# A chunked attention with feed-forward on 8 cores: P's transposes and AV three half steps behind the scores, and a new order inside the half step

**Trace summary.** The page is one execution under the profiler, slowest core; times in us unless marked ns, Lnnn a source line. Parts: engine busy times, 40 slices in busy tenths (PEclk is TensorE's granted clock), DMA queues, the critical chain, the costliest instruction groups (busy, mean ns, idle before and its releaser), DMA issues.

```text
span 828.3 us, 13576 instructions; the slowest of 8 cores (824.1 to 828.3 us)
## 1 busy us (share of the span) xinstructions
PE 778.8 (94%) x4332; PEld 357.8 (43%) x4332; DVE 328.8 (40%) x626; ACT 341.4 (41%) x880; POOL 214.4 (26%) x397
## 2 busy tenths in 40 slices
PE   4888889999999999689999999999999999999996
PEld 0444344444444444334444444444444444444443
DVE  2445545666666656724514450015420035200333
ACT  5276666666666666542232113320033400233210
POOL 8034476556655565642000000000000000000000
PEclk9999999999999999989999999999999999999999
DMA  9995587558755545979591211001210011200021
GB/s 137 176 170 116 103 124 117 97 100 130 130 102 98 106 60 102 253 231 167 170 308 55 90 62 40 1 1 63 90 51 1 1 52 60 93 1 1 19 84 51
DMA packets 29044, 78.96 MB, mean 95 GB/s; under 512 B 3632, under 2 KB 3952, under 8 KB 27824
## 3 DMA queue, kind: packets, MB, share of 16 engines
q0 software_dynamic: 14976, 29.37, 25.7%
q1 hardware_dynamic: 13856, 48.68, 18.4%
q10 hardware_dynamic: 144, 0.05, 0.0%
HBM read 90.47 MB, written 30.41 MB: 146 GB/s over the span
## 4 chain that ended last, share of the span: by engine, by line
PE 88%; DVE 5%; ACT 3%; issue 3%; DMA 1%; DVEq 0%; POOL 0%; SPq 0%; ACTq 0%; POOLq 0%
PE b_ps L401 40%; PE sc_ps L401 28%; PE av_ps L401 8%; PE tr_ps L401 7%; PE tr_ps L521 3%; ACT pex L773 2%; DVE nm L832 2%; DVE xring L900 1%; PE tr_ps L418 1%; DMA lamq<-llo 1%; DVE xres L900 1%; ACT vtok L801 0%; ACT vtok L797 0%; DVE pts L840 0%; ACT h L675 0%
## 5 line engine op out<-in xcount | busy, mean ns | idle before, releaser
L401 PE MATMUL sc_ps<-x1T,w1r 128*128 128x512 bf16 x768 | 169.2, 380 | 0.0
L768 ACT ACTIVATE hT<-sc_ps,cst_sb 128x512 bf16<-128x512 f32 x128 | 87.7, 687 | 176.7 <-PE sc_ps L401 176.6
L358 POOL TENSOR_SCALAR pex<-pex,rr 128x256 bf16<-128x256 bf16 x256 | 117.4, 471 | 157.1 <-DVE rr L853 156.9
L773 ACT ACTIVATE pex<-sc_ps,nm 128x256 bf16<-128x256 f32 x256 | 119.5, 477 | 62.8 <-DVE nm L832 59.8
L401 PE MATMUL b_ps<-xT,wqkvT 128*128 128x512 bf16 x512 | 124.7, 387 | 7.7 <-DMA xT<-xt 4.3
L401 PEld LDWEIGHTS sc_ps<-x1T,w1r 128*128 128x128 bf16 x768 | 74.9, 98 | 89.9 <-issue 1.3
L401 PE MATMUL b_ps<-w2sb,hT 128*128 128x512 bf16 x512 | 111.8, 379 | 0.0
L965 DVE SCALAR_TENSOR_TENSOR xres<-bbc,p,xres 128x1024 f32<-128x1024 f32 x16 | 20.5, 1279 | 155.1 <-ACT xres L814 155.1
L832 DVE TENSOR_REDUCE nm<-sc_ps 128x4 f32<-128x1024 f32 x64 | 77.3, 1207 | 1.7 <-PE sc_ps L401 1.3
L401 PEld LDWEIGHTS b_ps<-w2sb,hT 128*128 128x128 bf16 x512 | 50.1, 98 | 60.4
L401 PEld LDWEIGHTS b_ps<-xT,wqkvT 128*128 128x128 bf16 x512 | 46.4, 98 | 66.8 <-issue 22.4
(11 more groups left out here) (97 smaller groups left out, 646.3 us busy)
## 6 DMA issues: line engine op xcount, KB each, us to landing
w1img<-w POOLq DMA_DIRECT2D x32, 256.0 KB, 4.8
xres<-z1d SPq DMA_DIRECT2D x16, 512.0 KB, 3.2
out<-xres SPq DMA_DIRECT2D x32, 256.0 KB, 2.3
w1r<-w1img SPq DMA_DIRECT2D x3, 2048.0 KB, 22.2
xring<-x SPq DMA_DIRECT2D x10, 512.0 KB, 5.3
z1d<-xring SPq DMA_DIRECT2D x10, 512.0 KB, 4.9
w2img<-w POOLq DMA_DIRECT2D x20, 256.0 KB, 4.5
w2sb<-w2img SPq DMA_DIRECT2D x5, 1024.0 KB, 14.2
```

The costliest lines, as they stand in the source:

```text
L358: k = e.tensor_scalar(q, q, rr[:, (u % 2) * 4 + j:(u % 2) * 4 + j + 1], 1.0, ALU.mult, ALU.mult)
L401: return e.matmul(out, lhsT, rhs, start=start, stop=stop, skip_group_check=True)
L768: e.activation(hT[:, f * 512:f * 512 + 512], sc_ps[:, (n % 4) * 512:(n % 4) * 512 + 512], AF.Gelu, bias=cst[:, f:f + 1], scale=1.0).then_i ...
L773: return e.activation(pex[:, (u % 4) * 1024 + j * 256:(u % 4) * 1024 + j * 256 + 256], sc_ps[:, (u % 2) * 1024 + j * 256:(u % 2) * 1024 + ...
```

**Old kernel.**

| | us |
|---|---|
| median of 3 runs | 830.06 (829.93 to 830.15) |
| profiled execution, its own time | 829.87 |
| span of its slowest core | 828.3 |
| PE busy | 778.8 (94%) |
| ACT busy | 341.4 (41%) |
| DVE busy | 328.8 (40%) |
| POOL busy | 214.4 (26%) |
| chain that ended last, PE's share | 88% |

**Reference program.**

```python
# x: (8, 2048, 1024); 16 heads of 64; 8 chunks of 256 keys and queries
q, k, v = split(x @ Wqkv.T)                     # per head, per chunk
h1  = relu(log(pos + 1) @ Wl1.T + bl1)
lam = sigmoid(h1 @ Wl2.T + bl2).T               # (16, 2048): one factor per head and key
scores = einsum('bhnqd,bhnkd->bhnqk', qc, kc) * scale * lam
out = einsum('bhnqk,bhnkd->bhnqd', softmax(scores), vc) @ Wout.T + bout
x = layernorm(x + out)
probs = softmax(x @ Wr.T)                       # 8 experts, only the last one is used
y = (gelu(x @ W1[7] + b1[7]) @ W2[7] + b2[7]) * probs[:, 7:8]
x = layernorm(x + y)
```

**Change tried.** Transposes of P and AV of unit u move from half step u + 6 to u + 7, so there are 71 half steps. Inside a half step the order becomes scores, transposes, lam and Q or V, x1's transposes, K, wo, AV. The three later f32 lam matmuls and their sigmoids and splits go from half step 0 to half steps 1, 2 and 3. The 0/1 matrix and lam's parts have 128 rows (the added ones zero), and the constants' loads wait for the second to last piece of the first x block.

```diff
-HS = 70
+HS = 71
...
-    if i >= 6:
-        TR_USERS.append(("t", i - 6))
+    if i >= 7:
+        TR_USERS.append(("t", i - 7))
...
-    lamq = at("lamq", [64, 2048], BF16, offset=a_w2 + 20480)
-    sel = at("sel", [64, 1024], BF16, offset=a_w2 + 24576)
+    lamq = at("lamq", [128, 2048], BF16, offset=a_w2 + 20480)
+    sel = at("sel", [128, 1024], BF16, offset=a_w2 + 24576)
...
     def sync_program(e):
+        e.wait_ge(sem["xt02"], 16)
+        e.dma_start(sel[:, :], sel_d.ap()).then_inc(sem["c_sel"], 16)
+        e.dma_start(identbf[:, :], ident_bf_d.ap()).then_inc(sem["c_id"], 16)
         e.dma_start(cst[:, :], cst_d.ap()).then_inc(sem["cst"], 16)
-        e.dma_start(identbf[:, :], ident_bf_d.ap()).then_inc(sem["c_id"], 16)
-        e.dma_start(sel[:, :], sel_d.ap()).then_inc(sem["c_sel"], 16)
...
# tensor_program
                 score_unit(u)
-            if not odd and 0 < g < NP:
-                lam_rows(g)
+            if 0 <= u - 3 < NU:
+                p_transpose(u - 3)
             if not odd and g < NP:
+                if g:
+                    lam_rows(g)
                 q_unit(g)
...
-            if 0 <= u - 2 < NU:
-                p_transpose(u - 2)
-            if not odd:
-                if g == 0:
-                    lam_unit(1)
-                    lam_unit(2)
-                    lam_unit(3)
-                    lam_rows(0)
-                if g < NP:
-                    k_unit(g)
-            if i in WO_BY_HS:
-                wo_unit(WO_BY_HS[i])
-            if 0 <= u - 2 < NU:
-                av_unit(u - 2)
+            if 1 <= i <= 3:
+                lam_unit(i)
             if i in X1_BY_HS:
                 x1_transpose(X1_BY_HS[i])
+            if not odd and g < NP:
+                if g == 0:
+                    lam_rows(0)
+                k_unit(g)
...
+            if i in WO_BY_HS:
+                wo_unit(WO_BY_HS[i])
+            if 0 <= u - 3 < NU:
+                av_unit(u - 3)
...
# scalar_program
-            if 0 <= u - 2 < NU:
-                av_out(e, u - 2)
+            if 0 <= u - 3 < NU:
+                av_out(e, u - 3)
...
# vector_program
-            if 0 <= u - 2 < NU:
-                v = u - 2
+            if 0 <= u - 3 < NU:
+                v = u - 3
...
+            if i in X1_BY_HS:
+                x1_out(e, X1_BY_HS[i])
+            if not odd and g < NP:
+                k_out(e, g)
+            if 1 <= i <= 3:
+                lam_split(e, i)
...
-            if i in X1_BY_HS:
-                x1_out(e, X1_BY_HS[i])
```

More of the change, by code:

```diff
@@ L107, in build_nc @@
     z1_d = nc.dram_tensor("z1d", [T, C], F32, kind="Internal")
-    sel_np = np.zeros((64, 8, 2, 64), dtype=ml_dtypes.bfloat16)
+    sel_np = np.zeros((128, 8, 2, 64), dtype=ml_dtypes.bfloat16)
     for j in range(48):
         sel_np[j, (j % 16) // 2, j % 2, :] = 1.0
-    sel_d = nc.inline_tensor(sel_np.reshape(64, 1024), name="csel")
+    sel_d = nc.inline_tensor(sel_np.reshape(128, 1024), name="csel")
     ident_bf_d = nc.inline_tensor(np.eye(128, dtype=ml_dtypes.bfloat16), name="cidbf")
@@ L644, in tensor_program @@
                 h_unit(0, 1)
+            if i == 69:
                 h_unit(0, 2)
-            if i == 69:
+            if i == 70:
                 h_unit(0, 3)
+            if i in WO_BY_HS:
+                wo_unit(WO_BY_HS[i])
+            if 0 <= u - 3 < NU:
+                av_unit(u - 3)
         for f in range(4, 32):
@@ L679, in scalar_program @@
                          bias=bl1col, scale=wl1col).then_inc(sem["h1"], 1)
[L680 to L685, removed]
+        lam_sigmoid(e, 0)
+        q_out(e, 0)
         lam_out(e, 0)
@@ L708, in scalar_program @@
                     v_out(e, g + 1)
+            if 1 <= i <= 3:
+                lam_sigmoid(e, i)
             if 0 <= u < NU:
@@ L735, in scalar_program, with lam_sigmoid @@
                     x1_rows(e, 4 * gi + tt + 2)
+    def lam_sigmoid(e, s):
+        e.wait_ge(sem["lam_mm"], s + 1)
+        e.activation(lamrow[:, s * 512:s * 512 + 512], ap(sc_ps, 2048, 16, 0, s * 512, (1, 512)), AF.Sigmoid,
+                     bias=bl2col, scale=1.0).then_inc(sem["lam"], 1)
     def rstd_rows(e, t):
```

**Effect.** Run time stayed within half a per cent, up by 0.33%.

| | before | after |
|---|---|---|
| median, us | 829.93 | 832.76 |
| ratio, 95% interval | | 1.0033 (1.0021 to 1.0045) |
| span of the slowest core, us | 828.3 | 831.2 |
| PE busy, us | 778.8 (94%) | 773.7 (93%) |
| PE's share of the chain that ended last | 88% | 83% |

The kernel became 0.33% slower. The chain of work that ended last, from the page of the kernel before and then of the changed one, shows that DMA's share has grown from 1% to 3%. PE's own figures are no safe comparison: the trace of the changed kernel holds 4253 of the 4332 matmuls and that of the kernel before all of them, so PE's busy time and share read low after the change, and "issue" may read high.

A forecast was written before the change was run, and what follows sets the result against it. TensorE, busy 94% of the span, was taken to bound the kernel, leaving its idle time to win. 9.9 + 6.5 + 2 - 2 = 16.4 us gave 813.5 us, 8 in 10 between 808 and 821.

The forecast's parts named there:

- the term of the sum that failed: Start of the kernel: f32 matmuls put behind the first lam split matmul come on top, about 2 us lost.
- The gain on AV: Odd half steps before the output projections: all 9.9 us of AV's waits, really for P's transposed copy, go.
- The 6.5 us at lam: Before lam's matmul: about 6.5 of 6.9 us of waits for the projection's bank go, with transposes now ahead.
- 2 us won: Last half steps, without Q, K and V projections: only 2 of AV's 6.8 us of waits for P's copy go.
- lam's 128 rows: lam's matmul: full rows bring nothing; the switch from 64-row scores merely moves from behind lam to behind the scores.
- The risk that I named: ScalarE's Q and V copies delay 64 half steps by 0.35 us each: 22 us lost, about 836 us; slower given 0.04.

**Why the prediction was wrong.**

**The main cause is the start of the kernel.** With the constants' loads and the three f32 lam units back where they were, and everything else as changed, the kernel took 821.3 instead of 832.8 us, 1.0% faster than before. So the start lost 11.4 us. I had sized it at 2 us, and this is the term of the sum that failed. I saw that the f32 matmuls filled a wait for lam's split parts and that they would come on top. I took the arrival of the parts, 22.4 us, as fixed. But the change also moved the loads of the 0/1 matrix, the identity and the constants from 1 us to 13.9 us, right ahead of the parts on the same queue, and the last of the parts then took 11.7 instead of 6.2 us to land; the first K began at 29.9 instead of 23.9 us. This delay put into the kernel before, alone, made it 4.6 us slower (834.4 us); taken out of the changed kernel, alone, it gave 5.3 us (827.4 us). The f32 units put back alone gave 6.4 us (826.4 us). Their price in the trace is three times 1.03 us, a wait of 0.92 us for the last sigmoid, 2.23 us for a copy of Q that stands behind the first exponentials, and a V unit behind that wait which took 3.48 us, where others take 1.91; the granted clock was 0.83 from 50 to 60 us, a mixture of 2.4 and 1.2 GHz.

**The half steps gave less than half of what I had counted.** My terms for them were 9.9, 6.5 and 2 us, together 18.4. With the start as before, these are all that is left of the forecast, and the kernel was 8.3 us faster than before (821.3 against 829.6 us). The three paragraphs that follow say where they fell short. They go by the starts of the score matmuls, which are numbered by unit.

**The gain on AV was right, and about seven tenths of its size.** I said that AV's 9.9 us of waiting put down to the V copy are waits for P's transposed copy, and that all of them go. In the kernel before the two copies ended together (65.08 and 65.10 us in one such half step), and the row names the later. Seven of the eight waits lie between score units 4 and 18, where the changed kernel won 6.2 us, and one between 51 and 52, where it won 0.95. What is left is 0.36 us in an odd half step in place of 1.22 us: V takes some 1.7 us, but VectorE copies P only after the 1.2 us row maximum of the new scores, so the copy ends no earlier than V.

**The 6.5 us at lam were nearly all given back.** The waits before lam's matmul for the projection's bank, 6.9 us, did vanish. But from score unit 18 to 51, where most of them stood, the changed kernel won only 1.0 us, and from unit 23 on 0.36 us: four half steps take 20.66 us (units 24 to 28) against 20.67 before. Two waits of 0.35 us went, and in their place came 0.55 us at x1's transposes, which now follow P's in the one transpose bank with only lam and Q between, and 0.23 us before K, which now follows Q with no transposes between and finds lam's copy unfinished. From 60 to 340 us these two new waits add up to 4.9 and 2.0 us, as much as went. I counted what left a place and not what the new neighbours would wait for.

**At the end I counted 2 us won, and nothing was.** I had put the 2 us on AV's waits for the P copy in the last half steps, and from 340 us on these did fall, from 5.7 to 2.7 us. But there no Q and K stand between P's and x1's transposes, so x1's waited 3.19 and 2.06 us for P's copy, where in the kernel before P's had waited 1.77 us for x1's. Behind these waits the granted clock was 0.77 of full from 350 to 360 us and 0.83 from 360 to 370, and 7 of the 8 matmuls of an output projection took 3.19 us, where all 8 take 1.89 at full speed. This is no new loss as a whole: in the kernel before the clock was 0.66 from 350 to 360 us. From score unit 51 to the end the changed kernel went from 2.4 to 2.9 us behind. With x1's transposes alone moved behind K and the projections, the granted clock stayed at 1.00 in these stretches and the kernel took 826.1 us, 6.6 us less; an estimated 2.8 us of that is the lower clock that the kernel before pays for as well, so it is not all a repair of what the change had broken.

**lam's 128 rows brought nothing, as forecast.** Scores, lam and P's transposes together take 0.99 us from start to start after the change (66.27 to 67.26) and 0.98 before (0.54 and 0.44). The page TensorE: Matmul & The Clock Gate of the Trainium skill says (LDWEIGHTS) that the time of a weight load goes by its columns and not by its rows; the trace agrees within some 6 ns, with a median of 92 ns for lam's loads of 64 rows and 98 ns for those of 128.

**The risk that I named was not the one that came.** I had feared that ScalarE's Q and V copies would hold up every half step. From 60 to 430 us PE waited for neither in the changed kernel; at the start it waited 2.23 us for Q's copy and 1.2 us for V's.

With the loads, the f32 units and x1's transposes all three mended, the lag and the order of the rest kept, the kernel took 817.1 us, 0.9845 of before (0.983 to 0.986). So the deeper lag with its new order is a gain; the two edits at the start turned it into a loss, and the place of x1's transposes cost a further 4.2 us (821.3 against 817.1). That 817.1 us is only 3.6 us off the predicted 813.5 does not bear the sum out: it holds no loss at the start, x1's transposes stand in a place that I had not forecast, and part of the gain is the clock.

**What to carry to other kernels.**

Work that fills a wait is free only where it stands: before moving it, find out what the wait is for, and whether the same change makes that arrive later. On a DMA queue the order of issue is part of the schedule; a small load that the first matmul needs should not stand right behind a large one that could have gone out earlier. Where a bank has one buffer, list for every new order who follows whom in it, also in the half steps at the end where the filler between them is missing.

**What was not expected of the hardware.**

The last 16 KB piece of lam, which lands in 6.2 us in the kernel before, took 11.7 us when 368 KB of constants stood ahead of lam's pieces on their queue and 10.6 us when it was 240 KB (the matrix with 64 rows): a third fewer bytes took a fifth off the delay. The software queue moved the weights in the same stretch, with 87% of the DMA engines' time from 0 to 30 us. What shares these out between the queues stays open.

A delay at the start went through the whole attention unchanged: 4.77 us at score unit 3 and 4.77 us at unit 61, although VectorE, ScalarE and GpSimd are busy only 58 to 67% of the time from 60 to 330 us.

The same waits do not always bring the same clock. In one execution of the kernel before, behind the same 1.77 us wait, core 6 kept the full clock and took 824.1 us, while the other seven were granted 0.66 to 0.83 of it from 350 to 360 us and took 826.7 to 828.3 us. The time of the kernel is that of its slowest core, so it holds this loss. Why core 6 was spared is not shown.
